# Softmax sums of four batches by four column groups of TensorE, inverted once a step

**Profiler page.** The page is one execution under the profiler, slowest core; times in us unless marked ns, Lnnn a source line. Parts: engine busy times, 40 slices in busy tenths (PEclk is TensorE's granted clock), DMA queues, the critical chain, the costliest instruction groups (busy, mean ns, idle before and its releaser), DMA issues.

```text
span 3034.3 us, 40906 instructions
## 1 busy us (share of the span) xinstructions
PE 2978.1 (98%) x14451; PEld 2425.0 (80%) x14451; DVE 2027.6 (67%) x2514; ACT 1236.7 (41%) x1906; POOL 1922.3 (63%) x1340
## 2 busy tenths in 40 slices
PE   8999989999999999999999999999999999999899
PEld 7888768787878787788888888888888888888677
DVE  4332467776767776777767676767676767676785
ACT  4111265555555553434343434343434343433432
POOL 4222465554545455777777777777777777777554
PEclk9999999999999999999999999999999999999999
DMA  8343420212121214332244222253222542222421
GB/s 224 109 131 121 164 81 29 84 43 83 44 78 48 73 47 159 133 111 97 106 157 174 104 104 104 104 175 143 104 104 104 159 160 104 103 104 97 179 87 63
DMA packets 188127, 333.42 MB, mean 110 GB/s; under 512 B 10465, under 2 KB 103137, under 8 KB 185953
## 3 DMA queue, kind: packets, MB, share of 16 engines
q1 hardware_dynamic: 188000, 331.77, 31.8%
HBM read 256.24 MB, written 75.50 MB: 109 GB/s over the span
## 4 chain that ended last, share of the span: by engine, by line
PE 92%; DVE 2%; POOL 2%; issue 2%; ACT 1%; DMA 0%; DVEq 0%; SPq 0%; ACTq 0%; POOLq 0%
PE pair L2189 22%; PE pair L2127 22%; PE pair L299 6%; PE pair L313 6%; PE pair L1176 5%; PE pair L1062 5%; PE pair L1150 4%; PE pair L1133 4%; PE pair L2153 3%; PE pair L2709 3%; PE pair L2168 3%; PE pair L1088 3%; PE pair L1077 2%; PE pair L2162 2%; PE pair L1124 1%
## 5 line engine op out<-in xcount | busy, mean ns | idle before, releaser
L2071 DVE RECIPROCAL g_rsum<-pair 128x512 f32<-128x512 f32 x128 | 429.1, 3352 | 25.1 <-PE pair L2162 25.0
L2127 PE MATMUL pair<-g_xn_hi,g_wq_hi 128*128 128x512 f32 x1024 | 399.1, 390 | 0.9 <-ACT a_x2T_f L761 0.9
L2127 PE MATMUL pair<-g_xn_hi,g_wq_lo 128*128 128x512 f32 x1024 | 398.4, 389 | 0.0
L2127 PE MATMUL pair<-g_xn_lo,g_wq_hi 128*128 128x512 f32 x1024 | 398.4, 389 | 0.0
L2189 PE MATMUL pair<-g_wo_lo,g_at_hi 128*128 128x512 f32 x992 | 386.2, 389 | 0.0
L2189 PE MATMUL pair<-g_wo_hi,g_at_lo 128*128 128x512 f32 x992 | 386.2, 389 | 0.0
L2189 PE MATMUL pair<-g_wo_hi,g_at_hi 128*128 128x512 f32 x992 | 386.2, 389 | 0.0
L2057 DVE SCALAR_TENSOR_TENSOR g_res<-pair,g_tg,g_res 128x512 f32<-128x512 f32 x256 | 191.2, 747 | 260.5 <-PE pair L2189 257.9
L1743 POOL TENSOR_TENSOR g_wq_lo<-g_wq_raw,g_wq_hi 128x1024 fp32r<-128x1024 f32 x125 | 300.4, 2416 | 0.6 <-ACT g_wq_hi L1920 0.6
L1920 ACT ACTIVATE g_q_hi<-g_q_raw 128x512 fp32r<-128x512 f32 x128 | 80.9, 632 | 502.6 <-POOL g_q_raw L1835 502.6
L1835 POOL TENSOR_TENSOR g_q_raw<-g_q_raw,g_rot_b 128x512 f32<-128x512 f32 x128 | 224.8, 1757 | 56.5 <-DVE g_rot_b L2039 56.5
(11 more groups left out here) (256 smaller groups left out, 7075.7 us busy)
## 6 DMA issues: line engine op xcount, KB each, us to landing
g_wq_raw<-in_L_Wq SPq DMA_DIRECT2D x64, 1024.0 KB, 7.2
g_wo_raw<-in_L_Wo SPq DMA_DIRECT2D x62, 1024.0 KB, 6.3
values_split<-c_v SPq DMA_DIRECT2D x64, 256.0 KB, 2.8
keys_split<-c_k SPq DMA_DIRECT2D x32, 512.0 KB, 2.7
xn_turned<-a_x2T SPq DMA_DIRECT2D x16, 1024.0 KB, 8.1
g_k<-keys_split SPq DMA_DIRECT2D x32, 512.0 KB, 3.3
g_v<-values_split SPq DMA_DIRECT2D x32, 512.0 KB, 7.6
c_cx_raw<-in_ctxT SPq DMA_DIRECT2D x16, 512.0 KB, 7.4
```

The source lines that it names most:

```text
L2071: V.reciprocal(rsum[:, :], p_sum[:, :]).then_inc(rsum_done, 1)
L2127: mm = M(bank[:, :], w[a][:, i, cols], x[b][:, i, :], start=(i == 0 and t == 0), stop=(i == KT - 1 and t == 2))
```

**Starting point.**

| what | before |
|---|---|
| median of 3 runs | 3036.13 us |
| profiled execution | 3036.2 us, its span 3034.3 us |
| busy: TensorE (PE), VectorE (DVE), GpSimd (POOL), ScalarE (ACT) | 98%, 67%, 63%, 41% of the span |
| share of the chain that ended last | PE 92%, DVE 2%, POOL 2% |
| granted TensorE clock, mean | 0.995 of full speed |
| reciprocals of the sums (VectorE) | 128, 3352 ns each, 429.1 us |
| lo parts of Wo on VectorE (128x1024) | 91 recorded, 2105 ns each |
| lo parts of Wq on GpSimd (128x1024) | 125 recorded, 2416 ns each |
| plain float32 product of 512 columns, L1133, recorded | 256 for 128 in the program |
| loads of 1 MB of Wo and 512 KB of V between 1400 and 2600 us, issue to landing | 6.0 and 7.7 us |

**Reference program.**

```python
q = apply_rope(q).reshape(b, t, kv_h, g, d)          # 4 query heads for each key head
logits = jnp.einsum('btkgd,bTkd->bkgtT', q, k) * ATTN_MULT
logits = MAX_ATTN_VAL * jnp.tanh(logits / MAX_ATTN_VAL)
logits = jnp.where(mask, logits, -1e+30)
weights = jax.nn.softmax(logits, axis=-1)
attn = jnp.einsum('bkgtT,bTkd->btkgd', weights, v).reshape(b, t, h * d)
return attn @ Wo
```

**Patch.** In steps 0 to 30 the masked weights of the four batches stay in four tiles (`weights`), in float32. One call of `sums` multiplies each with 32 columns of ones, in plain float32, into its own 32 partitions of one bank. VectorE takes one reciprocal of that bank. Four of its rows are stored to DRAM and read back into all 128 partitions (1 MB). ScalarE copies the unscaled values out of their banks (`pv_keep`), and VectorE multiplies them by the inverse sums later (`scale`). All four lo parts of Wq move from GpSimd to VectorE, and the last quarter of Wo too. The last step keeps the old way. The order of the lists around this changes.

```diff
# TensorE
+    def values(n, b):
+        buf = (prob + wide)[b]
+        pe.wait_ge(prob_lo, FIRST + n * NB + b + 1)
+        if b == 0:
+            pe.wait_ge(v_land, 16 * n + 16)
+        pe.wait_ge(pv_kept, FIRST + n * NB + max(b - 1, 0))
+        for t, (p, r) in enumerate(SPLIT):
+            mm = M(p_pv[b % 2][:, :], v[p][:, bcols(b)], buf[r][:, :], start=(t == 0), stop=(t == 2))
+        mm.then_inc(pv_done, 1)
+
+    def sums(n, bank, first=False):
+        pe.wait_ge(rsum_done, FIRST + n)
+        pe.wait_ge(masked, FIRST + n * NB + NB)
+        for b in range(NB):
+            mm = M(bank[b * COLS:(b + 1) * COLS, :], ones[:, 0:COLS], weights_of(b, first), start=True, stop=True)
+        mm.then_inc(sum_done, 1)
...
-        values(n, 2)
+        values_(n, 2)
         out(6, range(2, G))
+        if not last:
+            sums(n, p_sum)
         out(7)
-        values(n, 3)
+        values_(n, 3)
# SyncE, after load_v(n + 1)
+        if not z.last:
+            sp.wait_ge(rsum_done, FIRST + n + 1)
+            sp.dma_start(inv_rows, rsum[0:P:P // NB, :]).then_inc(inv_out, 16)
+            sp.wait_ge(inv_out, 16 * n + 16)
+            sp.dma_start(inverse_of(z.first), inv_rows.rearrange("(o b) n -> o b n", o=1)
+                         .to_broadcast([P, NB, BANK])).then_inc(inv_in, 16)
# VectorE
+        def wq_low(m):
+            dve.wait_ge(wq_hi, FIRST + (n + 1) * 4 + m + 1)
+            subtract_hi(V, wq, part("wq", m // 2, m % 2)).then_inc(wq_lo, 1)
+
+        def invert():
+            dve.wait_ge(sum_done, FIRST + n + 1)
+            dve.wait_ge(inv_out, 16 * n)
+            V.reciprocal(rsum[:, :], (p_sum_first if z.first else p_sum)[:, :]).then_inc(rsum_done, 1)
+
+        def scale(b):
+            dve.wait_ge(inv_in, 16 * n + 16)
+            dve.wait_ge(pv_kept, FIRST + n * NB + b + 1)
+            t = at["raw"][:, :, bcols(b)]
+            V.tensor_tensor(t, t, heads(inverse_of(z.first)[:, b, :]), ALU.mult).then_inc(attn_done, 1)
...
-        normalise(0)
+        wq_low(0)
         add(4)
-        normalise(1)
+        wq_low(1)
         add(5)
-        normalise(2)
-        if z.last:
-            wo_split_dve(n, 0, wo_last)
-        add(6, 7)
-        normalise(3)
-        if not z.last:
-            for i in range(NR):
-                rotate(n + 1, i)
-                if i < 3:
-                    wo_split_dve(n, i, wo)
+        wq_low(2)
+        add(6)
+        invert()
+        wq_low(3)
+        add(7)
+        rotate(n + 1, 0)
+        wo_split_dve(n, 0, wo)
+        rotate(n + 1, 1)
+        scale(0)
+        scale(1)
+        wo_split_dve(n, 1, wo)
+        wo_split_dve(n, 2, wo)
+        rotate(n + 1, 2)
+        scale(2)
+        scale(3)
+        wo_split_dve(n, 3, wo)
+        rotate(n + 1, 3)
# ScalarE, steps 1 to 30, from the hi part of the last weights on
+        softmax_hi(3)
+        quarters("wq", wq, n + 2, wq_hi, (3,))
+        for b in range(1, NB):
+            pv_keep(b)
+        rot_round(n + 1, 0)
+        quarters("wo", wo, n + 1, wo_hi, range(4))
+        rot_round(n + 1, 1)
         attn_hi(0)
+        attn_hi(1)
+        rot_round(n + 1, 2)
+        rot_round(n + 1, 3)
+        attn_hi(2)
+        attn_hi(3)
# GpSimd, steps 1 to 30
+        for b in range(NB):
+            mask_probs(b)
+            prob_split(b)
+        rotated(n + 1, 0)
+        rotated(n + 1, 1)
+        attn_split(0)
+        attn_split(1)
+        rotated(n + 1, 2)
+        rotated(n + 1, 3)
+        attn_split(2)
+        attn_split(3)
```

More of the change, by code:

```diff
@@ L1584, in pe_last_turns, with pe_turns_kept @@
         n_turn(BATCH - 1, 1)
+    def pe_turns_kept():
         pe.wait_ge(kept["n"], 2 * BATCH)
@@ L1614, in linear_attention_moe_stage, with gqa_stage @@
     return Stage(early, run, sems, rest)
-def gqa_stage(nc, banks, kept_tiles, x_in, xnT, k_in, v_in, gate, Wq, Wo, x_out):
+def gqa_stage(nc, banks, kept_tiles, x_in, xnT, k_in, v_in, gate, Wq, Wo, inv_rows, x_out):
     HD, NH, NKV = 128, 32, 8
@@ L1657, in gqa_stage @@
     res = sb("res", [P, NB, DM])
+    wide = [split(f"prob{i}", [P, BANK]) for i in range(2, NB)]
+    weights = sb("weights", [P, NB, BANK])
+    inv = sb("inv", [P, NB, BANK], over="weights")
+    weights_first = Arena(nc, "g_", FLOOR + 115 * 1024)("weights_first", [P, NB, BANK])
     high = Arena(nc, "g_", FLOOR + 195 * 1024 + 64)
@@ L1668, in gqa_stage, with weights_of, inverse_of, prob_of @@
     p_proj, p_s, p_y = banks[0:2], banks[2:4], banks[6:8]
-    p_pv, p_sum = [banks[4], p_proj[1]], banks[5]
-    p_pv_first = [banks[4], banks[7]]
+    p_pv, p_sum, p_sum_first = banks[4:6], p_proj[1], p_y[1]
+    COLS = P // NB
+    def weights_of(b, first=False):
+        return (weights_first if first else weights)[:, b, :]
+    def inverse_of(first):
+        return res[:, 2:4, :].rearrange("p r (b n) -> p (r b) n", n=BANK) if first else inv[:, :, :]
+    def prob_of(z, b):
+        if z.last:
+            return prob[b % 2]
+        return {**(prob + wide)[b], "raw": weights_of(b, z.first)}
     const_in, const_pool, const_act = sem("const_in"), sem("const_pool"), sem("const_act")
@@ L1804, in body_sp @@
         if z.first:
-            for b in range(NB):
-                sp.dma_start(res[:, b, :], x_in[b]).then_inc(res_in, 16)
             rest[2]()
@@ L1816, in body_sp @@
             reload(z, NB - 1)
+        if not z.last:
[4 more added lines that the diff above has]
+                         .to_broadcast([P, NB, BANK])).then_inc(inv_in, 16)
+        if z.first:
+            sp.wait_ge(attn_done, FIRST + NB)
+            for b in range(NB):
+                sp.dma_start(res[:, b, :], x_in[b]).then_inc(res_in, 16)
         if z.closes:
@@ L1849, in mask_probs @@
         def mask_probs(b):
-            e = prob[b % 2]["raw"][:, :]
+            e = prob_of(z, b)["raw"][:, :]
             pool.wait_ge(exp_done, FIRST + n * NB + b + 1)
@@ L1856, in prob_split @@
             pool.wait_ge(prob_hi, FIRST + n * NB + b + 1)
-            subtract_hi(nc.gpsimd, prob[b % 2], lambda t: t[:, :]).then_inc(prob_lo, 1)
+            subtract_hi(nc.gpsimd, prob_of(z, b), lambda t: t[:, :]).then_inc(prob_lo, 1)
         def attn_split(b):
@@ L1863, in body_pool @@
         if z.first:
-            for b in range(3):
+            for b in range(NB - 1):
                 mask_probs(b)
                 prob_split(b)
+            mask_probs(3)
+            rest[1]()
+            prob_split(3)
+            rotated(1, 0)
+            rotated(1, 1)
             attn_split(0)
[L1868 to L1871, removed]
             attn_split(1)
[L1873 to L1877, removed]
+            rotated(1, 2)
             attn_split(2)
-            wo_split(0, 3, wo)
-            rotated(1, 2)
             attn_split(3)
@@ L1884, in body_pool @@
             return
[L1886 to L1894, removed]
-        attn_split(0)
[L1896 to L1908, removed]
-        if not z.last:
-            for i in range(NR):
-                rotated(n + 1, i)
-                if i == 0:
-                    wo_split(n, 3, wo)
+        if z.last:
+            for b in range(2):
+                mask_probs(b)
+                prob_split(b)
+            mask_probs(2)
+            prob_split(2)
+            attn_split(0)
+            mask_probs(3)
+            wo_split(n, 1, wo_last)
+            prob_split(3)
+            wo_split(n, 2, wo_last)
+            wo_split(n, 3, wo_last)
+            for b in range(1, NB):
+                attn_split(b)
+            return
+        for b in range(NB):
+            mask_probs(b)
+            prob_split(b)
+        rotated(n + 1, 0)
+        rotated(n + 1, 1)
+        attn_split(0)
+        attn_split(1)
[3 more added lines that the diff above has]
+        attn_split(3)
         if z.closes:
@@ L1932, in first_act @@
     def first_act():
-        for done in (const_act, wq_hi, wo_hi, rot_hi, tanh_done, exp_done, prob_hi, at_hi):
+        for done in (const_act, wq_hi, wo_hi, rot_hi, tanh_done, exp_done, prob_hi, at_hi, pv_kept):
             act.sem_inc(done, 1)
@@ L1940, in softmax @@
         def softmax(b):
-            e = prob[b % 2]["raw"][:, :]
+            e = prob_of(z, b)["raw"][:, :]
             act.wait_ge(s_done, FIRST + n * NB + b + 1)
-            act.wait_ge(pv_done, FIRST + n * NB + max(b - 1, 0))
+            if b == 0:
+                act.wait_ge(sum_done, FIRST + n)
+            if z.last:
+                act.wait_ge(pv_done, FIRST + n * NB + max(b - 1, 0))
             A(e, p_s[b % 2][:, :], ACT.Tanh, scale=SCALE).then_inc(tanh_done, 1)
@@ L1950, in softmax_hi, with pv_keep @@
             act.wait_ge(masked, FIRST + n * NB + b + 1)
-            round_hi(prob[b % 2], lambda t: t[:, :]).then_inc(prob_hi, 1)
+            round_hi(prob_of(z, b), lambda t: t[:, :]).then_inc(prob_hi, 1)
+        def pv_keep(b):
+            act.wait_ge(pv_done, FIRST + n * NB + b + 1)
```

(170 more changed lines are left out.)

6 lines of the change are left out of this document (3 added, 3 removed).

**Outcome.** The edit cost 3.8% of the run time.

The changed kernel takes 3151.61 us (median of 4 runs, 3150.25 to 3155.24), beside 3036.25 us before (four runs as well). The ratio is 1.038, 95% interval 1.0367 to 1.0393. The change costs 115 us.

A forecast was written before the change was run, and what follows sets the result against it. The prediction took PE, 98% busy, to bound the kernel, so only matmul slots removed help and lists reaching PE late hurt. It summed 3036 - 22 + 55, near 3068 us, and predicted 3066 us, 8 times in 10 between 3008 and 3130.

The forecast's parts named there:

- TensorE saves 22 us: Sums of 31 steps: eight float32r products a step go, 56 us; column-group float32 products come, 34 us; PE saves about 22.
- The last lo part of Wo is 1.3 us late, because VectorE's list grew: VectorE's list after the second projection: that part ready near 2027.0 us, the output product needing it due at 2025.7.
- The first score waits 0.8 us more: Last rotation ends near 2029.1 us, before at 2025.96; the first score waits some 0.8 us more for it.
- A wait costs its own length, 2 us a step and 55 us in all: PE's waits in the attention steps: about 2 us a step, 60 us over 30 steps, entered in the sum as 55.
- The inverse rows land just in time: Queued behind 2.5 MB of Wo and V, they land near 2016.5 us, when the first scaling wants them; later shifts VectorE's list.
- VectorE's saved reciprocals lie where it has room: Three reciprocals saved on VectorE, 10 us a step, lie where it has room; its list after the second projection counts.

**Why the prediction had the direction and not the size.**

The main cause of the outcome: the change moves four multiplications by the inverse sums, 4.9 us a step, to a place in VectorE's list between the second query projection and the next step's output products, where that list had no room for them. TensorE then waits 2.24 us in an ordinary step for the last lo part of Wo, and behind the wait its granted clock falls to one half for a while, which costs some 1.7 us more in 22 of 30 steps. With the multiplications left out alone, the kernel took 3058.4 us in place of 3151.6: 93 of the 115 us. With the trip by DRAM and GpSimd's lo parts of the values of two batches left out as well, it took 3014.8, below the kernel before: those lo parts now stand between GpSimd's second and third rotation, and with the multiplications alone left out TensorE still waited 0.6 to 0.7 us in an ordinary step for the lo part that GpSimd makes of the last rotation.

- *TensorE saves 22 us.* Nearly right: the sums of a step cost 1.2 us in place of 1.81, so 19 us. With the multiplications, the trip by DRAM and GpSimd's lo parts of the values of two batches left out, the kernel took 3014.8 us beside 3038.4 before, and a step 50.32 us in place of 50.91.
- *The last lo part of Wo is 1.3 us late, because VectorE's list grew.* Right in kind and place, too small: 2.24 us. A scaling was put at 0.7 us, its length while it read a bank. Beside GpSimd, with both operands in SBUF, it took 1.2 us in an ordinary step (2.39 and 2.48 us for two). The lo parts of Wo were put at 1.9 us, behind a first one of 1.47, and took 1.55 (3.44 us for two, 1.21 for the last), which hid part of that error: 2.1 us more and 1.05 us less turn 1.3 us into some 2.3.
- *The first score waits 0.8 us more.* It was mostly not seen as a wait: PE's slow stretch after the first one covers it. It came back as 0.66 us once the gap was filled with products of no use.
- *A wait costs its own length, 2 us a step and 55 us in all.* This is the step that failed. The standstill of 2.24 us is followed in most steps by about eight products 0.43 us apart, at a granted clock near one half. With products of no use put in the gap, the slow stretch was gone from the ordinary steps and the kernel took 3131.5 us, 20 us less, although a new wait took part of it back. The sum had 2 us a step where most steps lost 3.95. The clock is the largest part of the miss and not all of it: without the slow stretch the time is still 65 us above the forecast, by the longer waits and the three steps below.
- *The inverse rows land just in time.* Right for the ordinary steps: they landed 0.8 to 1.8 us before the first scaling, and without the trip by DRAM the step stayed at 54.35 us. Wrong in the three steps that start a group, where SyncE's list holds the store back behind a reload. Without the trip the kernel took 3133.6 us, so this is 18 us. The prediction named the risk and gave it no price.
- *VectorE's saved reciprocals lie where it has room.* Right: VectorE's busy time fell from 67% to 61% of the span, and the time rose.

The forecast was 3066 us, 3008 to 3130; measured were 3151.6. The sum was 3036 - 22 for TensorE + 55 for waits, which makes 3069; the 55 stood for 2 us in each of 30 steps, which is 60. Both slips are small beside a miss of 85 us. The trace of the changed kernel has 88 us more of waits than before (those for the late rows among them) and 41 us of slow products; 3036 - 19 (0.61 us in 31 steps) + 88 + 41 makes 3146, and the rest is at the edges of the waits, 0.1 us each.

Two other arrangements of the lists won back little or nothing. With two scalings put behind the last rotation the kernel took 3160.2 us: TensorE waited 2.5 us for the addition that empties a bank in place of the lo part. With the last quarter of Wo back on GpSimd it took 3139.6 us, with three shorter waits. Of all that was run, only less work in that stretch brought the time near that of the kernel before. How much of the 93 us is the scaling's own length (0.68 us at least for one) and how much the contention with GpSimd was not tried apart.

**What to carry to other kernels.**

Price work that an engine gives up or takes on in the stretch where it stands, not by busy time: here VectorE lost 6 points of its busy share and became the bottleneck. When an operand moves from a bank to SBUF, take the instruction's length from a row of the new form, beside the neighbour that will run then. And when TensorE never waits, a wait of 2 us may cost more than 2 us: look in a trace for slower products behind such a wait before its price enters a sum. Also look at the steps that are not like the others: three steps of 32 gave 17 us here.

**What the runs showed of the hardware.**

- After a standstill of 2.24 us in a stream of products, the granted clock averaged 0.53 over a stretch of 3.4 us behind it, and starts were 0.43 us apart. In 8 of 30 steps a standstill as long had no slower starts behind it. With a quarter of Wo back on GpSimd, three waits of 1.2, 0.5 and 1.1 us within 9 us left the clock at 1.00.
- A VectorE multiplication of 128x512 took 690 to 694 ns with one operand in a bank, in all 128 cases, and 679 to 1783 ns with both in SBUF. GpSimd pays too: its subtraction for the lo part of a query took 1296 ns on average before and 1654 ns after.
- Four column groups of plain float32 products of 512 columns took 1.0 us for eight recorded instructions, where those of a full-width product start 0.43 us apart.
